# Attention output of a vision tower: float32 turns and projection replaced by split halves, DMA transposes and three 16-bit products

### What does this kernel compute?

```python
# h: the class token and 256 tokens of an image (dim 256), 32 images; layer norm before
q = xn @ Wq; k, v = split(xn @ Wkv)                   # 16 heads of 64, q and k RMS-normalised
dots = einsum('bhid,bhjd->bhij', q, k)
attn = softmax(dots, axis=-1)
out = einsum('bhij,bhjd->bhid', attn, v)              # b, 16, s, 64
out = out.transpose(0, 2, 1, 3).reshape(b, s, 1024)   # the attention output
h = h + out @ Wo                                      # Wo: 1024 x 256, the output projection
h = h + ffn(layernorm(h))                             # a small gated network on 64 features
```

### What does the change do?

For groups 0 to 3 of the first three images and groups 0 and 1 of the last one (14 of 16), the float32 TensorE transposes and ScalarE's copies from PSUM go. Instead ScalarE writes the high 16-bit half of a group from SBUF, GpSimd the low half, and the sync engine issues one DMA transpose for the group; it stands in the same in-order stream as the transposes of the probabilities. The projection of these groups is three 16-bit matmuls for each pair of heads and token tile, where there was one float32 matmul. Groups 2 and 3 of the last image stay as they were, except that ScalarE's copy scales them.
For this the weights `wo` are split once: ScalarE sums their squares, TensorE adds the sums over partitions, GpSimd takes a power for a scale, ScalarE writes the scaled high half and VectorE the low half (slots 3 and 4 of the first image). VectorE's residual addition now multiplies by the inverse of the scale as well. Before, one ScalarE pass over `wo` had put a scale into it.

```diff
@@ class ClassDirections @@
+            pe.wait_ge(self.wo_summed, 1)
+            mm(psum[4][:, 0:1], self.ones[:, :], self.wo_sum[:, :], start=True, stop=True).then_inc(self.wo_totalled, 1)
...
     def scalar(self, act, part):
+        if part == 0:
+            run(wt.wo16[0][:, :, :], wt.wo[:, :, :], ACT.Square, accum_out=self.wo_sum[:, :]).then_inc(self.wo_summed, 1)
         if part == 3:
-            act.wait_ge(self.class_done, 1)
-            self.nc.scalar.activation(self.wt.wo[:, :, :], self.wt.wo[:, :, :], ACT.Copy,
-                                      scale=self.wt.unscale[:, 1:2]).then_inc(self.wo_scaled, 1)
+            act.wait_ge(self.wo_scaled, 1)
+            run(wt.wo16[0][:, :, :], wt.wo[:, :, :], ACT.Copy, scale=wt.wo_scale[:, 0:1]).then_inc(self.wo_high, 1)
+
+    def gpsimd(self, pool, part):
+        if part == 1:
+            pool.wait_ge(self.wo_bounded, 1)
+            pool.tensor_tensor(self.wt.wo_scale[:, 3:4], self.wo_total[:, :], self.wt.half[:, 0:1],
+                               ALU.pow).then_inc(self.wo_rooted, 1)
...
+            dve.wait_ge(self.wo_high, 1)
+            self.nc.vector.scalar_tensor_tensor(wt.wo16[1][:, :, :], wt.wo[:, :, :], wt.wo_scale[:, 0:1],
+                                                wt.wo16[0][:, :, :], ALU.mult, ALU.subtract).then_inc(self.wo_low, 1)
...
-CLASS_SLOTS = {0: 2, 2: 3}
+CLASS_SLOTS = {0: (2,), 2: (3,), 4: (4,)}
...
-BACK = [("ot0", -3, "act"), ("ot1", -2, "act"), ("ot2", 0, "act"), ("ot3", 4, "act"),
-        ("pt", 5, "dve"), ("wo", 9, "dve"), ("z2t", 11, "dve"), ("s", 12, "act"), ("y", HEADS + 10, "dve")]
-LAST_BACK = [("ot0", -6, "act"), ("ot1", -3, "act"), ("ot2", 0, "act"), ("ot3", 4, "act"),
+BACK = [("pt", 5, "dve"), ("wo", 9, "dve"), ("z2t", 11, "dve"), ("s", 12, "act"), ("y", HEADS + 10, "dve")]
+LAST_BACK = [("ot2", 0, "act"), ("ot3", 4, "act"),
...
+TURN_OUT = [{-3: 0, -2: 1, 0: 2, 4: 3}] * (BATCHES - 1) + [{-6: 0, -3: 1}]
...
+        out_halves = [r[:, 3072:4096].rearrange("p (i t k) -> p i t k", i=2, t=TT) for r in room]
...
+            def turn_out(b, j):
+                n = nth_out(b, j)
+                sp.wait_ge(s["ohi_ready"], n + 1)
+                sp.wait_ge(s["olo_ready"], n + 1)
+                wait_out_turned(sp, n - 2)
+                if b.add:
+                    back.wait_ready(sp, b + -1, "wo")
+                sp.dma_start_transpose(ot16[:, j, :, :],
+                                       out_halves[n % 2][:, :, :, :].rearrange("p i t k -> p (i t k)")
+                                       ).then_inc(out_turned[n % 2], 16)
+
             for b in range(BATCHES):
                 for h in range(HEADS):
                     turn_probs(At(b), h)
+                    slot = h + EXP_LAG
+                    if b and turned_out_in(At(b - 1), slot) is not None:
+                        turn_out(At(b - 1), turned_out_in(At(b - 1), slot))
+                    if turned_out_in(At(b), slot - HEADS) is not None:
+                        turn_out(At(b), turned_out_in(At(b), slot - HEADS))
...
+            def low_outputs(b, j):
+                n = nth_out(b, j)
+                pool.wait_ge(s["ohi_ready"], n + 1)
+                cols = slice(j * 4 * DH, (j + 1) * 4 * DH)
+                hi, lo = (out_halves[n % 2][:, i, :, :] for i in range(2))
+                pool.tensor_tensor(lo, o[:, :, cols], hi, ALU.subtract).then_inc(s["olo_ready"], 1)
...
-                    if c < PAIRS:
-                        mm(dst, ot[:, c, t * P:(t + 1) * P], wt.wo[:, c, :], start=(c == 0), stop=False)
+                    if by_dma:
+                        for n, (i, j) in enumerate(PARTS):
+                            mm(dst, ot16[:, c // 2, (i * TT + t) * 2 + c % 2, :], wt.wo16[j][:, c, :],
+                               start=(c == 0 and n == 0), stop=False)
+                    elif c < PAIRS:
+                        mm(dst, ot[:, c % 4, t * P:(t + 1) * P], wt.wo[:, c, :], start=(c == 0), stop=False)
...
+            def high_outputs(b, j):
+                n = nth_out(b, j)
+                wait(act, s["o_copied"], b, GROUPS, j + 1)
+                wait_out_turned(act, n - 2)
+                cols = slice(j * 4 * DH, (j + 1) * 4 * DH)
+                run(out_halves[n % 2][:, 0, :, :], o[:, :, cols], ACT.Copy).then_inc(s["ohi_ready"], 1)
...
+                if b.add:
+                    dve.wait_ge(s["olo_ready"], nth_out(b + -1, q) + 1)
...
-                    bs.did(tt(h1[:, 0, :], output_bank(b, 0), x[b.add][:, 0, :], ALU.add))
-                    tt(h1[:, 1, :], output_bank(b, 1), x[b.add][:, 1, :], ALU.add).then_inc(s["back_copied_dve"], 1)
+                    bs.did(add_scaled(h1[:, 0, :], output_bank(b, 0), back_to_x, x[b.add][:, 0, :], ALU.mult, ALU.add))
+                    add_scaled(h1[:, 1, :], output_bank(b, 1), back_to_x, x[b.add][:, 1, :],
+                               ALU.mult, ALU.add).then_inc(s["back_copied_dve"], 1)
```

More of the change, by code:

```diff
@@ L98, in __init__ @@
         self.wo = sb("wo", [P, PAIRS, DIM])
+        self.wo16 = None
+        self.wo_scale = sb("wo_scale", [P, 4])
         self.consts = sb("consts", [P, 2 * P])
@@ L172, in __init__ @@
         self.directions = sb("directions", [HEADS, 2, DIM])
-        self.ones = sb("ones", [P, 1])
+        self.ones = sb("ones", [P, P])
+        self.wo_sum = sb("wo_sum", [P, 1])
+        self.wo_total = sb("wo_total", [P, 1])
         self.directions_done, self.directions_ready = sem("directions_done"), sem("directions_ready")
         self.class_done, self.turned, self.copied = sem("class_done"), sem("turned"), sem("copied")
-        self.wo_scaled = sem("wo_scaled")
+        self.wo_summed, self.wo_totalled, self.wo_bounded, self.wo_rooted = (
+            sem(n) for n in ("wo_summed", "wo_totalled", "wo_bounded", "wo_rooted"))
+        self.wo_scaled, self.wo_high, self.wo_low, self.wo_step = (
+            sem(n) for n in ("wo_scaled", "wo_high", "wo_low", "wo_step"))
     def direction(self, which):
@@ L202, in tensor @@
             for c in range(PAIRS):
-                last = mm(psum[7][0:HEADS, DIM:DIM + 1], blocks[:, 2, c, :], self.ones[:, :], start=(c == 0),
+                last = mm(psum[7][0:HEADS, DIM:DIM + 1], blocks[:, 2, c, :], self.ones[:, 0:1], start=(c == 0),
                           stop=(c == PAIRS - 1))
@@ L207, in scalar, with link @@
     def scalar(self, act, part):
+        run, wt = self.nc.scalar.activation, self.wt
+        if part == 0:
+            run(wt.wo16[0][:, :, :], wt.wo[:, :, :], ACT.Square, accum_out=self.wo_sum[:, :]).then_inc(self.wo_summed, 1)
         if part == 3:
-            act.wait_ge(self.class_done, 1)
-            self.nc.scalar.activation(self.wt.wo[:, :, :], self.wt.wo[:, :, :], ACT.Copy,
-                                      scale=self.wt.unscale[:, 1:2]).then_inc(self.wo_scaled, 1)
+            act.wait_ge(self.wo_scaled, 1)
[5 more added lines that the diff above has]
+                               ALU.pow).then_inc(self.wo_rooted, 1)
     def vector(self, dve, part):
         copy, psum, wt = self.nc.vector.tensor_copy, self.psum, self.wt
+        ts = self.nc.vector.tensor_scalar
+        def link(ins, n):
+            ins.then_inc(self.wo_step, 1)
+            dve.wait_ge(self.wo_step, n)
         if part == 0:
@@ L222, in vector @@
                  psum[1][:, 0:2 * LC * HEADS].rearrange("p (c n) -> p c n", c=LC)).then_inc(self.copied, 1)
-        if part == 3:
+            dve.wait_ge(self.wo_totalled, 1)
+            ts(self.wo_total[:, :], psum[4][:, 0:1], 2.0 ** -80, None, ALU.max).then_inc(self.wo_bounded, 1)
+        if part == 2:
+            scale, inverse, out, root = (wt.wo_scale[:, i:i + 1] for i in range(4))
+            dve.wait_ge(self.wo_rooted, 1)
+            bits = root.bitcast(I32)
+            link(ts(bits, bits, 0x7F800000, None, ALU.bitwise_and), 1)
+            ts(scale, root, W_RANGE, None, ALU.mult).then_inc(self.wo_scaled, 1)
+            dve.wait_ge(self.wo_scaled, 1)
+            link(self.nc.vector.reciprocal(inverse, scale), 2)
+            link(ts(out, inverse, wt.unscale[:, 1:2], None, ALU.mult), 3)
+            link(ts(inverse, scale, wt.value_scale[:, 0:1], None, ALU.mult), 4)
+        if part == 4:
             dve.wait_ge(self.class_done, 1)
-            copy(wt.z[:, :], psum[7][0:HEADS, 0:DIM]).then_inc(self.copied, 1)
+            ts(wt.z[:, :], psum[7][0:HEADS, 0:DIM], wt.wo_scale[0:HEADS, 1:2], None, ALU.mult).then_inc(self.copied, 1)
             copy(wt.scc[:, :], psum[7][0:HEADS, DIM:DIM + 1]).then_inc(self.copied, 1)
+            dve.wait_ge(self.wo_high, 1)
+            self.nc.vector.scalar_tensor_tensor(wt.wo16[1][:, :, :], wt.wo[:, :, :], wt.wo_scale[:, 0:1],
+                                                wt.wo16[0][:, :, :], ALU.mult, ALU.subtract).then_inc(self.wo_low, 1)
     def wait_copied(self, eng, n):
@@ L283, in preamble_program @@
         w_t, blocks = cls.w_t, cls.blocks
-        ones = sb("ones", [P, P])
+        ones = cls.ones
```

(69 more changed lines are left out.)

2 lines of the change are left out of this document (1 added, 1 removed).

### What did one profiled run look like?

The page is one execution under the profiler, slowest core; times in us unless marked ns, Lnnn a source line. Parts: engine busy times, 40 slices in busy tenths (PEclk is TensorE's granted clock), DMA queues, the critical chain, the costliest instruction groups (busy, mean ns, idle before and its releaser), DMA issues.

```text
span 363.1 us, 8277 instructions; the slowest of 8 cores (357.9 to 363.1 us)
## 1 busy us (share of the span) xinstructions
PE 305.7 (84%) x2923; PEld 217.9 (60%) x2923; DVE 265.4 (73%) x805; ACT 243.5 (67%) x618; POOL 201.8 (56%) x178
## 2 busy tenths in 40 slices
PE   2795357999696799997999999898998898997965
PEld 1795353464365476674777756676775686774622
DVE  5799997834756763987677468979968776677576
ACT  4697363134977585894756689877789988279224
POOL 6499990071499285389267626946672964063020
PEclk9999999977775685886888678799999878899978
DMA  7994012730232243433344216332343243166000
GB/s 182 291 293 139 0 69 86 59 25 3 58 60 59 60 89 80 37 86 60 60 82 66 58 38 81 60 88 58 89 89 84 64 90 88 31 117 102 16 29 29
DMA packets 76689, 28.63 MB, mean 79 GB/s; under 512 B 72404, under 2 KB 74712, under 8 KB 76520
## 3 DMA queue, kind: packets, MB, share of 16 engines
q1 hardware_dynamic: 76504, 28.07, 37.5%
q10 hardware_dynamic: 144, 0.03, 0.0%
HBM read 9.21 MB, written 2.10 MB: 31 GB/s over the span
## 4 chain that ended last, share of the span: by engine, by line
PE 42%; DVE 20%; ACT 12%; issue 8%; POOL 4%; DMA 1%; SPq 1%; DVEq 0%; ACTq 0%; POOLq 0%
PE bank L1536 10%; PE bank L1608 6%; PE bank L1550 4%; DVE i_scaled L1819 4%; PE bank L1497 4%; PE bank L1478 3%; ACT i_e L1686 3%; PE bank L1559 3%; DVE i_g L2042 3%; PE bank L1638 2%; ACT turning L1781 2%; ACT i_kt L1736 1%; ACT i_qt L1731 1%; PE bank L515 1%; PE bank L1568 1%
## 5 line engine op out<-in xcount | busy, mean ns | idle before, releaser
L1447 POOL TENSOR_TENSOR k_w<-i_e,k_w 128x512 f16<-128x512 f32 x64 | 74.0, 1159 | 83.3 <-ACT k_w L1703 78.2
L1686 ACT ACTIVATE i_e<-bank,i_nb,i_rq 128x256 f32<-128x256 f32 x128 | 71.1, 565 | 9.0 <-DVE i_scaled L1819 9.0
L1819 DVE TENSOR_SCALAR_CACHE_REDUCE i_scaled<-bank,i_nrq,i_nru 128x256 f32<-128x256 f32 x128 | 64.0, 538 | 1.5 <-PE bank L1478 1.5
L1536 PE MATMUL bank<-k_w,i_xnt 128*128 128x512 f16 x192 | 57.3, 445 | 7.1 <-DVE i_xnt L1903 5.8
L1497 PEld LDWEIGHTS bank<-i_v,k_w 128*128 128x128 f16 x768 | 32.5, 105 | 16.5 <-issue 14.5
L1703 ACT ACTIVATE k_w<-i_e 128x512 f16<-128x512 f32 x64 | 40.2, 629 | 1.5
L1497 PE MATMUL bank<-i_v,k_w 128*128 128x64 f16 x768 | 37.2, 203 | 4.3 <-DVE d_w_t L1846 4.1
L1536 PEld LDWEIGHTS bank<-k_w,i_xnt 128*128 128x128 f16 x192 | 19.7, 110 | 31.0 <-issue 18.5
L1608 PE MATMUL bank<-k_wo,d_w_t 128*128 128x256 f32 x128 | 35.8, 427 | 0.0
L1478 PE MATMUL bank<-i_kt,i_qt 64*128 64x256 f16 x384 | 32.2, 311 | 0.0
L1550 PE MATMUL bank<-i_xnt,k_w 128*128 128x256 f16 x192 | 27.2, 302 | 4.6 <-DVE i_v L1925 2.7
(11 more groups left out here) (276 smaller groups left out, 662.6 us busy)
## 6 DMA issues: line engine op xcount, KB each, us to landing
k_w<-wkv SPq DMA_DIRECT2D x2, 1024.0 KB, 14.5
d_w_t<-wqk_t SPq DMA_DIRECT2D x1, 2048.0 KB, 23.3
k_w<-wq SPq DMA_DIRECT2D x1, 1024.0 KB, 8.7
k_wo<-wo SPq DMA_DIRECT2D x1, 1024.0 KB, 25.5
tokens<-turning SPq DMA_DIRECT2D x4, 256.0 KB, 2.1
k_w<-k_w SPq DMA_TRANSPOSE x64, 2.8
out<-x_all SPq DMA_DIRECT2D x4, 256.0 KB, 2.3
x_all<-tokens SPq DMA_DIRECT2D x16, 48.0 KB
```

The costliest lines, as they stand in the source:

```text
L1447: pool.tensor_tensor(lo, e[h % EXP_BUFS][:, :, :], hi, ALU.subtract).then_inc(s["plo_ready"], 1)
L1536: last = mm(bank[:, :], xnt16[:, i, c, t * P:(t + 1) * P], wt.w16[j][:, c, col:col + 512], start=(n == 0), stop=(n == 5))
L1686: run(e[h % EXP_BUFS][:, t, :], score_bank(b, h)[:, t * SEQ:(t + 1) * SEQ], ACT.Exp, scale=rq[b.parity][:, t, h:h + 1], bias=nb[:, t, h:h ...
L1819: ts(scaled[t][:, :], score_bank(b, h)[:, t * SEQ:(t + 1) * SEQ], nrq[:, t, h:h + 1], nru[:, t, h:h + 1], ALU.mult, ALU.min, accum_out=nb[ ...
```

### How fast was the old version?

| what | value |
|---|---|
| median of 3 runs | 365.48 us (364.34 to 367.64) |
| profiled execution, its own time | 364.93 us |
| span of its slowest core (core 5) | 363.1 us |
| spans of the eight cores | 357.9 to 363.1 us |
| mean granted TensorE clock, core 5 | 0.857 |
| PE (TensorE matmul) busy | 305.7 us, 84% |
| PEld (TensorE weight load) busy | 217.9 us, 60% |
| DVE (VectorE) busy | 265.4 us, 73% |
| ACT (ScalarE) busy | 243.5 us, 67% |
| POOL (GpSimd) busy | 201.8 us, 56% |
| transposes by DMA | 64, median 2.8 us from issue to landing |

### What was predicted before the run?

TensorE was taken to set the pace in the steady stretch (91.89 of 100 us busy). From 365.5 us, 2.8 us of TensorE work came off and 1 us was given back: 363.7 us, range 358.0 to 369.5 us.

### What happened to the run time?

Run time went up by 2.1%.

| | before | changed |
|---|---|---|
| median | 364.9 us (4 runs) | 373.2 us (4 runs, 372.1 to 374.4) |
| profiled execution, its own time | 364.93 us | 372.56 us |
| spans of the eight cores, median | 362.5 us | 368.4 us |
| mean granted TensorE clock of the cores | 0.855 to 0.866 | 0.803 to 0.817 |

The ratio is 1.021, with a 95% interval of 1.016 to 1.026: the change made the kernel slower. The ratio is taken from the runs alone in which no die ran slower than the other, so it is not quite the quotient of the two medians (8.3 us, 2.3%).

What follows compares the result with a forecast made beforehand.

Steps and rivals of the forecast that it cites:

- What TensorE would be relieved of: Turning and projecting pieces on TensorE: 7.6 us before, 6.8 us after; 0.8 us less for three images, 0.4 us for the last.
- That what TensorE loses in work the kernel gains in time: Steady stretch, TensorE setting the pace at clock 0.87: the change is worth what leaves TensorE's stream, 2.8 us, less new waits.
- GpSimd's 16 us in its idle time: 14 more GpSimd passes of 1.16 us each, 16 us in all, placed in its idle time.
- The transposes hidden, and the weights' split cheap: 14 transposes of about 2.8 us, issued two slots ahead, mostly hidden; 1 us given back for the weights' split and small waits.
- The strongest way to the other side: Group 3's chain ends after TensorE needs it, 2 us each image, and probabilities' transposes come late: 370 us; slower by over 1%: 0.19.

### Why was the prediction wrong?

The prediction was 363.7 us (358.0 to 369.5), most likely no change or a little faster. The kernel took 373.2 us for the 364.9 us before (ratio 1.021). Three steps failed: TensorE's relief was sized at 0.8 us an image where it was 4.6 us; the forecast took this relief off the time at an unchanged clock, where TensorE's half-speed time grew by some 42 us; and it put GpSimd's passes at nothing, where leaving them out won 7.3 us (365.5 us for 372.8 us).

**The main cause: TensorE ran at half speed through heads 10 to 12 of the last image.** Until head 10 of that image the changed kernel is level with the one before (316.5 and 316.9 us); at head 13 it is 6.4 us behind (331.6 and 325.2 us), and its median core ends 5.9 us later. From 315 to 330 us TensorE was busy for all 15 us at a granted clock of 0.50, its lower level of 1.2 GHz, and finished 118 matmul records; before, 188 in 13.7 us at 1.00. Both kernels fall to half speed at about 300 to 306 us. Before, the clock came back within 6.8 us, behind the dense float32 projection of image 2. With the 16-bit projection and small matmuls behind it, it stayed down for 24 to 34 us on every core. When both kernels were measured again the changed one took 372.8 us and the one before 365.2 us. There, putting image 2 alone back to float32 transposes and float32 matmuls took 6.1 us off (366.7 us) although it gives TensorE more to do; heads 8 to 13 then took 16.4 us instead of 26.0 us, and head 8 had come no earlier. Eight dense 16-bit matmuls of 128x512 that nothing reads, put right behind the changed projection of image 2, brought the clock back after 10.2 to 13.7 us; they cost about 3.5 us themselves, and the time stayed at 372.6 us. The Trainium skill, "TensorE: Matmul & The Clock Gate", section "What's actually happening", says that the default state is throttled and that activity releases the throttle. This case agrees only in part: the clock was back after 6.8 us of work in the kernel before, but the changed kernel's trace has 24 us and more at the lower level with TensorE busy throughout.

**The changed products alone are not enough on every core; GpSimd's passes belong to it.** Without the 14 GpSimd passes for the low halves, and with all 16-bit products kept, the kernel took 365.5 us, 7.3 us less than the changed one, and only one core of eight had a long half-speed stretch there (17.1 us). With the products but none of the side work, on another chip, it was two of eight cores (23.9 us). With the products and the passes it was all sixteen of two traces (17.1 us on one, 23.9 or 34.1 us on fifteen). With float32 products for image 2 it was none of 32 cores in four traces, with the side work of all images or without. So in these traces the long stretch came with the 16-bit products alone, and the passes made it the rule. How a pass of GpSimd moves the clock's return was not isolated; that they shift when TensorE gets its work in the stretch after the fall is a guess.

Point by point:

- *What TensorE would be relieved of* (0.8 us for each image, 2.8 us in all): the step failed in its size. The forecast divided the 35.8 us of the float32 projection by 128 records as if they were 128 matmuls, and then counted 16 of these for an image. There were 64 matmuls, two records each, 0.56 us each. An image gave up 9.0 + 3.1 = 12.1 us and took on 48 x 26.1 / 168 = 7.5 us: 4.6 us less, not 0.8. A check was at hand: 4 images x 16 matmuls is 64, not 128. The Trainium skill, "FP8 and Floating Point Precision", section "TensorE Precision Notes", gives a true float32 matmul four passes through the array; the rows agree in cost, 0.56 us against 0.14 us for a 16-bit one of the same shape (27.2 us for 192).
- *That what TensorE loses in work the kernel gains in time*: failed. The products and turns fell from 48.2 to 31.8 us of busy time (26.1 + 4.4 + 1.3), yet TensorE's total only fell from 305.7 to 304.3 us. Other groups of it grew, with the same matmuls in them: the 768 value matmuls from 37.2 to 40.1 us, the 384 score matmuls from 32.2 to 34.3 us. The half-speed time in a core's span rose from 56 to 97 us (means of the eight cores). The sum had priced all work at one clock. The clock also tells what became of the relief ahead of the last image (each image taken from its head 0 to the next one's). Image 1 took 62.3 us on the four cores of the changed kernel with 6.8 us at half speed, and 66 us on the four with 17.1 us; before, most cores took 66.4 us, with 10.2 us. Image 2 took 63 us on all eight, with 13.7 us at half speed; before it took 59.5 to 60.1 us on seven, with 3.4 us. Most of what image 1 gained on half of the cores, image 2 gave back.
- *GpSimd's 16 us in its idle time*: failed. The passes took 16.4 us, as sized, but not for free: leaving them out took 7.3 us off the kernel. The larger part of this seems to have come by the clock. From head 10 of image 1 to head 4 of image 2 it took 37.3 us without them for 41.4 us with them, but also had less half-speed time there (1.6 to 1.9 us, for 4.2 or 11.6 us, on cores that show 0.81). Where the half-speed time is the same, the passes themselves cost less: 62.3 us for 61.5 to 61.7 us in image 1 (6.8 us at half speed in both), 62.7 to 63.1 us for 62.3 us in image 2 (13.7 us in both), on such cores; so some 0.7 us for each image. VectorE shows how they cost: its operations that overlap such a pass stretch, by about 5 us on the mean core in all, and without the passes its busy time behind 85 us was 202.0 us, not 207.4 us (means of the cores). One case, from the changed kernel's trace (GpSimd, then VectorE; start, busy us):

```profile
276.33 1.16 POOL L1513 TENSOR_TENSOR k_w<-d_w_t,k_w 128x512 f16<-128x512 f32 x1
```

```profile
276.39 1.17 DVE L2153 TENSOR_SCALAR i_g<-turning,k_cols 128x128 f32<-128x128 f32 x1 [0.41 <-ACT turning L1889]
```

```profile
L2153 DVE TENSOR_SCALAR i_g<-turning,k_cols x4: 286/592/1172, 213.2 to 360.5; 128x128 f32<-128x128 f32 x4
```

  The third row has the least, median and greatest duration in ns of that operation: 286 ns with no GpSimd work beside it, 1172 ns beside the pass, to its end. The Trainium skill, "SBUF — State Buffer", section "Who interferes with whom", says that VectorE, in a mode that uses both of its port pairs, shares one of them with GpSimd: who issues first holds it for its whole instruction, and the other blocks. It counts `tensor_scalar` among the operations that can enter such a mode, and this pair of rows, with GpSimd 0.06 us ahead, fits it.
- *The transposes hidden, and the weights' split cheap*: right. TensorE never waited ahead of the 16-bit products (idle 0.0 us), the transposes landed in 3.1 us, and VectorE's pass over the weights took 2.4 us. The changed kernel lagged by 2.4 us from head 9 of the first image on, and the lag was gone (0.4 us) by its last head.
- *The strongest way to the other side* (group 3 late for TensorE, and the probabilities' transposes delayed; 370 us): right that more GpSimd work was a danger, wrong in the way. Group 3 was never late (the same idle 0.0 us), and the probabilities' transposes took 2.7 us from issue to landing, for 2.8 us before. That its 370 us lie nearer to the result than the forecast is luck.

### What carries over to other kernels?

Before pricing a matmul by a group's row, divide by the matmuls that the program issues, not by the records of the row. Look at the granted clock of each stretch, and at what TensorE did before it rose: where dense work stands right behind a fall, as here, taking that work out can cost more than it weighs, and which of the dense pieces to keep is worth a try, one image at a time (keeping one image in float32 won 6.1 us here). And work put into an engine's idle time is not always free (7.3 us here): leave it out once, to see what it costs, and compare stretches of like clock, to see by which way.

### What did the runs show of the hardware that was not expected?

- In the last image of the changed kernel TensorE stayed at 0.50 for 24 to 34 us on all cores while its busy time had no gap (15.00 of 15.00 us); on the core looked at closely, 16.4 of 23.9 us were matmuls of 4 to 64 columns or of 16 or 64 rows.
- Cores of one chip that ran the same program (the 16-bit products without the side work) took 350.3 to 352.9 us or 359.8 to 362.9 us. About 7 us of this were one half-speed stretch in the last image, which two of them had and four had not.
- The same kernel before took 355.2 us on one chip and 365 us in the other two measurements. In the four traces from that faster chip 24 of 32 cores never had the granted clock of 0.81; in the first measurement all cores had it for some 115 to 130 us, and in the last one all but 4 of 32. That less work for TensorE is worth less and the side work costs more where the clock is high is a reading of these runs, not shown: with all side work and the old TensorE stream it was 372.8 against 355.2 us there, and this was not run on another chip.
